# A graph attention layer on one core: adjacency in strips of 1024 targets, 24 sources to a code

## The chip, the cores and the metric

The kernel runs on one core of a Trainium2 chip. The metric is device time in microseconds, the median of several runs of the whole program. TensorE is called PE here (PEld is its weight load), VectorE DVE, ScalarE ACT, GpSimd POOL and SyncE SP.

## What is computed

There are N = 8192 nodes with 128 features. `adj` is a dense float32 matrix of 8192 x 8192 zeros and ones (268 MB), `adj[s, m] = 1` where source s feeds target m. It holds the diagonal and about four other sources for each target.

```python
h = relu(layernorm(x))
h_prime = (h @ weight.T).reshape(n, 4, 32)
alpha_src = sum(h_prime * att_src, -1); alpha_dst = sum(h_prime * att_dst, -1)
C = alpha_src[None, :, :] + alpha_dst[:, None, :]
tau = adj.T[..., None] * exp(maximum(0.2 * C, C))
z = einsum('mnh,nhf->mhf', adj.T[..., None] * tau / tau.sum(1, keepdims=True), h_prime)
out = x + z.reshape(n, 128) + bias
```

## The kernel before

The kernel reads the whole matrix once and keeps of it only lists of sources. Targets come in 64 tiles of 128, handled as 32 pairs; so do sources, in 64 tiles.

*Node table.* First `x` is loaded, normalised and projected on PE, four tiles at a time (`turn`, `project`, `keep_half`), and the rows of 132 numbers (alpha_src and h_prime) are written to `node_table` in HBM, each row 528 bytes. ACT and DVE each copy one half of every group.

*Loads.* SP issues the adjacency (`load`, L311 to L320). One load is 16 source tiles by 256 targets, 2 MB, so each row segment is 1 KB; four loads make a pair of target tiles. There are eight ring buffers, and a load waits until the one two before it has landed. The last pair is loaded tile by tile in segments of 512 bytes (L341).

*Codes.* For each source tile and target tile, `pack` (L442) loads the 128 x 128 adjacency block into PE as weights, read as the upper bf16 halves of the floats, and multiplies it by `pack_w`, whose eight columns hold powers of two. The result, in `ps_codes` in PSUM, is for each target one number per 16 sources: a code whose bits are the adjacency. A target has 512 codes, nearly all zero.

*Search.* On DVE, `find_codes` (L732) waits for the four packs of its pair and finds the 16 largest codes of each target, in two rounds of eight, with MAX8, FIND_INDEX8 and MATCH_REPLACE8 over 512 columns. `decode` takes up to three sources out of each code and counts them. `list_edges` gives each source of the tile a place among up to 768 edges, by a prefix sum on PE (`offsets`) and two comparisons, `of_target`. `spread` (L473) copies the lists to the edges by matmul, ACT copies them out of PSUM to `edge_rows` (`keep_edges`), and `pick_sources` makes the indices.

*Edges.* POOL gathers the table's rows by twelve indirect DMAs a pair (`gather`, L384). DVE adds the logits, ACT takes the exponential, DVE multiplies (`logits`, `weigh`), PE sums per target (`sum_edges`, L488), DVE divides and adds `x` (`finish`), and ACT stores.

*Order.* Every engine has its own hand-written order of slots, one per pair of tiles; inside `slots` (L277) most run in a loop. In slot q PE packs the loads of pair q+1 while DVE works on pair q: `find_codes` and `decode` of q, `pick_sources` of q-1, `finish` of q-3, `logits` and `weigh` of q-2, `list_edges` of q. If a code has more than three sources, or a target or tile too many, a dense path is taken at the end; with this data it isn't.

Of the kernel before, what the change touches and what calls it, by code (L numbers as in the profile page):

```python
# [26 lines left out]
PACK = 16  # L28
GPT = P // PACK
# [5 lines left out]
PAIR = 2  # L35
LEAST = 2.0 ** -126
# [4 lines left out]

class Steps:


    def __init__(self, sem, total, q, before=0):
        self.sem, self.base, self.n = sem, q * total + before, 0
# [6 lines left out]
    def wait(self, engine, n=None):  # L53
        engine.wait_ge(self.sem, self.base + (self.n if n is None else n))


def const_layout(n_codes):

    widths = [("before", P), ("slot", SLOTS), ("edge_of", BLOCKS), ("pack", GPT)]
    at, cols = 0, {}  # L60
    for name, w in widths:
        cols[name] = (at, at + w)
        at += w
    return cols, at


def gat_kernel(nc, x, adj, weight, att_src, att_dst, bias, eye, consts, edges, masks, out, force_dense=False):
    N, F = x.shape
    T = N // P
    PAIRS = T // PAIR  # L70
# [4 lines left out]
    CODES = N // PACK  # L75
    PG = 4
    GROUPS = T // PG
    RING = 8
    CHUNKS = RING // PAIR
    CT = T // CHUNKS  # L80
    HALVES = CHUNKS // PAIR
# [7 lines left out]
    IN_FLIGHT = 2  # L89
    X_PARTS = 4  # L90
    assert CODES == 512 and LW * 3 <= 512

    cols, n_const = const_layout(CODES)
    table = nc.dram_tensor("node_table", (N, ROW), F32, kind="Internal").ap()

    with ExitStack() as ctx:  # L96
# [6 lines left out]
        def sem(name):  # L103
# [3 lines left out]
        ring = sb("ring", [P, RING, CT, PAIR * P])  # L107
# [5 lines left out]
        pack_w = sb("pack_w", [P, GPT], BF16)  # L113
        att_col = sb("att_col", [P, 2])
        alpha_dst = sb("alpha_dst", [P, T, HEADS])
        codes_left = sb("codes_left", [P, PAIR, CODES])
# [32 lines left out]
        z_last = codes_left[:, 0, 0:PAIR * F].rearrange("p (b f) -> p b f", f=F)  # L149
# [7 lines left out]
        x_norm = of_target[:, :, 0:PG * P].rearrange("p u (a f) -> p u a f", f=F)  # L157
        spare = edge_rows[:, 1].rearrange("p a b -> p (a b)")
        h_T = spare[:, 0:2 * PG * P].rearrange("p (u n) -> p u n", u=2)
# [7 lines left out]
        table_rows = [gathered_all[:, w * PG:(w + 1) * PG, 0:ROW] for w in range(2 * NB // PG)]  # L167
        table_rows += [ap[:, 0:PG * ROW].rearrange("p (a c) -> p a c", c=ROW) for ap in
                       (codes_left[:, :, :].rearrange("p b c -> p (b c)"),
                        edge_rows[:, 0, 8:NB, :].rearrange("p n c -> p (n c)"))]  # L170
        ROW_BUFFERS = len(table_rows)
        CODES_ROWS, EDGES_ROWS = ROW_BUFFERS - 2, ROW_BUFFERS - 1


        ring_flat = ring[:, :, :, :].rearrange("p a b c -> p (a b c)")
# [24 lines left out]
        ps_codes = psum("ps_codes", [P, 2, PAIR, CODES])  # L200
        ps_edge = psum("ps_edge", [P, 2, 512])
# [3 lines left out]
        def edge_view(ap):  # L205

            return ap[:, :, 0:3 * LW].rearrange("p k (b c) -> p k b c", c=LW)


        names = (  # L210

            "waits_held weights_in consts_in pack_ready "

            "att_zeroed att_ready projection_ready projection_kept moments_ready root_ready root_done rstd_ready "
            "normed turned relued projected rows_kept halves_kept rows_free biased "

            "codes_free decode degree_ready offset_done lists_done first_found of_target_ready edges_spread edges_kept "

            "place_steps idx_ready gathered0 gathered1 gathered_last logit_added logit_ready tau_ready tau_masked weighted "
# [11 lines left out]
        LAST_GATHERED = ["gathered1", "gathered_last"]  # L231
# [9 lines left out]
        def keep_half(copy, g, w, k):  # L241

            got = ps_edge[:, k, 0:2 * EXT].rearrange("p (a c) -> p a c", c=EXT)
            rows = table_rows[w][:, 2 * k:2 * k + 2, :]
            copy(rows, got[:, :, 0:ROW])  # L245
            at_tile = g * PG + 2 * k
            dst = alpha_dst[:, at_tile:at_tile + 2, :] if isinstance(g, int) else alpha_dst[:, bass.ds(at_tile, 2), :]
            return copy(dst, got[:, :, ROW:EXT])

        def lagged(i, u, lag):  # L250

            n = u - lag
            return i + n // 2, n % 2

        def tile_blocks(part):

            return slice(0, NB) if part is None else slice(part * BLOCKS, (part + 1) * BLOCKS)

        def tiles_of(part):

            return slice(0, PAIR) if part is None else slice(part, part + 1)

        def sums_of(part):

            if part is None:
                return ps_sum[:, 0:PAIR * VAL]
            return ps_edge[:, part, 0:VAL]

        def tile_chunk(k):

            return ring[:, k].rearrange("p t m -> p (t m)").rearrange("p (t m) -> p t m", m=P)

        def waited(engine):

            engine.sem_inc(S["waits_held"], 1)

        def slots(engine, slot, first, last, even_from, even_to):  # L277

            for s in range(first, even_from):
                slot(s // 2, s % 2, s)  # L280
            with engine.Fori(even_from // 2, even_to // 2) as i:
                for u in range(2):
                    slot(i, u, None)
            for s in range(even_to, last):
                slot(s // 2, s % 2, s)
# [773 lines left out]
```

## Time and profile before

| what | value |
|---|---|
| runs | 970.18 us median, 969.82 to 974.89, three runs |
| profiled execution | span 975.5 us |
| busy | PE 503.8 us (52%), PEld 474.4 (49%), DVE 654.8 (67%), ACT 85.5 (9%), POOL 471.7 (48%) |
| DMA | 303.87 MB in all, mean 311 GB/s |
| adjacency loads | x128, 2048 KB each, 13.4 us from issue to landing |
| granted clock of TensorE | 0.671 of full speed |

The busy shares are means over the span. The profiled execution's own time is its span; no other figure is given for it, and it lies above all three timed runs. "Issue to landing" holds for two loads in flight at once.

### The profile page before, as it was taken

To read this page: it belongs to the slowest core of one execution; us is meant where nothing else is said; L and a number is where in the kernel's file an instruction comes from. 1 tells how busy PE (TensorE), PEld (TensorE's weight loads), DVE (VectorE), ACT (ScalarE), POOL (GpSimd) and SP (SyncE) were. 2 spreads that over 40 slices of the span, in tenths; PEclk is the share of its full clock that TensorE was granted. 3 is DMA by queue.
4 is the path that set the end of the run, shared out by engine and by line. 5 is a ranking of instruction groups with operands and counts; after the bars stand their busy time and mean duration, and the time that the engine had idled before them with its cause. 6 is when DMAs were issued, how large, how long until landed. Compare 5 with 4: busy or idle time off the path is not lost.

```text
span 975.5 us, 17813 instructions
## 1 busy us (share of the span) xinstructions
PE 503.8 (52%) x5897; PEld 474.4 (49%) x5897; DVE 654.8 (67%) x2282; ACT 85.5 (9%) x150; POOL 471.7 (48%) x420
## 2 busy tenths in 40 slices
PE   0553445564555555556555455555655555544543
PEld 0453334454555545556555355555555544534443
DVE  5543877766766677666567677767676667776573
ACT  1131010000000000000000000000000000000000
POOL 0363074645555444444555544444555544544563
PEclk9997557767755565575667665557566676567676
DMA  8999999999999999999999999999999999999821
GB/s 242 335 290 248 331 340 339 336 344 333 339 343 341 345 341 327 331 340 344 321 329 345 342 342 344 339 337 341 334 337 338 345 344 341 335 331 234 209 50 34
DMA packets 298392, 303.87 MB, mean 311 GB/s; under 512 B 10472, under 2 KB 290056, under 8 KB 298369
## 3 DMA queue, kind: packets, MB, share of 16 engines
q1 hardware_dynamic: 276080, 273.31, 91.3%
q0 software_dynamic: 13568, 26.08, 8.5%
q10 hardware_dynamic: 8720, 4.20, 1.5%
q8 instruction: 12, 0.20, 0.1%
q14 instruction: 12, 0.09, 0.0%
HBM read 299.25 MB, written 8.52 MB: 315 GB/s over the span
## 4 chain that ended last, share of the span: by engine, by line
DMA 89%; issue 3%; SPq 3%; POOL 3%; DVE 2%; PE 0%; POOLq 0%; ACT 0%; DVEq 0%
DMA ring<-in_adj 87%; POOL gathered L384 3%; DMA gathered<-node_table,src_idx 1%; SPq L296 1%; SPq L319 1%; SPq L298 0%; PE ps_edge L488 0%; SPq L306 0%; DVE top_at L759 0%; DVE top_at L748 0%; DVE codes_left L750 0%; DVE top_code L744 0%; POOLq L96 0%; DVE top_code L755 0%; PE ps_codes L442 0%
## 5 line engine op out<-in xcount | busy, mean ns | idle before, releaser
L384 POOL DMA_INDIRECT gathered<-node_table,src_idx x384 | 438.5, 1142 | 430.4 <-DVE src_idx L878 293.6
L488 PE MATMUL ps_sum<-gathered,edge_rows 128*128 128x132 f32 x744 | 161.7, 410 | 128.0 <-DVE gathered L904 128.0
L488 PEld LDWEIGHTS ps_sum<-gathered,edge_rows 128*128 128x128 f32 x744 | 155.0, 316 | 130.8 <-DVE gathered L904 130.8
L473 PE MATMUL ps_edge<-lists,of_target 128*128 128x149 f32 x768 | 175.9, 404 | 40.1 <-ACT edge_rows L599 33.9
L473 PEld LDWEIGHTS ps_edge<-lists,of_target 128*128 128x128 f32 x768 | 158.2, 280 | 49.5 <-issue 43.1
L442 PE MATMUL ps_codes<-pack_w,ring 128*128 128x8 bf16 x3968 | 121.7, 167 | 97.1 <-DMA ring<-in_adj 97.0
L442 PEld LDWEIGHTS ps_codes<-pack_w,ring 128*128 128x128 bf16 x3968 | 117.8, 101 | 107.2 <-DMA ring<-in_adj 105.0
L744 DVE MAX8 top_code<-ps_codes 128x8 f32<-128x512 f32 x64 | 41.6, 690 | 163.6 <-PE ps_codes L442 162.5
L599 ACT COPY edge_rows<-ps_edge 128x894 f32<-128x894 f32 x64 | 57.9, 904 | 547.6 <-PE ps_edge L473 547.6
L464 PE MATMUL ps_misc<-degree,const_sb 128*128 128x2 f32 (+1 forms) x66 | 19.0, 358 | 126.0 <-DVE degree L820 126.0
L464 PEld LDWEIGHTS ps_misc<-degree,const_sb 128*128 128x128 f32 x66 | 16.3, 306 | 129.0 <-DVE degree L820 122.6
L848 DVE SCALAR_TENSOR_TENSOR of_target<-edge_no_sb,edge_end,of_target 128x768 f32<-128x768 uint16 x64 | 65.1, 1018 | 2.3
L904 DVE TENSOR_TENSOR gathered<-gathered 128x1536 f32<-128x1536 f32 (+1 forms) x33 | 56.4, 1709 | 1.1
L755 DVE MAX8 top_code<-codes_left 128x8 f32<-128x512 f32 x64 | 41.3, 685 | 5.0 <-DVE codes_left L750 3.7
L748 DVE FIND_INDEX8 top_at<-top_code,ps_codes 128x8 uint32<-128x512 f32 x64 | 43.4, 690 | 0.0
L759 DVE FIND_INDEX8 top_at<-top_code,codes_left 128x8 uint32<-128x512 f32 x64 | 43.1, 685 | 0.0
L750 DVE MATCH_REPLACE8 codes_left<-top_code,ps_codes 128x512 f32<-128x512 f32 x64 | 43.1, 680 | 0.0
L845 DVE TENSOR_SCALAR of_target<-edge_no_sb,lists 128x768 f32<-128x768 uint16 x64 | 39.5, 617 | 1.1
L369 POOL TENSOR_TENSOR x_all<-x_all,edge_rows 128x512 f32 x16 | 20.5, 1280 | 28.3 <-DVE of_target L705 27.9
L605 ACT ACTIVATE tau<-logit 128x48 f32<-128x48 f32 (+1 forms) x33 | 8.0, 242 | 257.8 <-DVE logit L891 257.8
L416 PE MATMUL ps_sum<-lists,of_target 128*128 128x128 f32 x32 | 6.1, 321 | 31.7 <-issue 21.6
L245 DVE COPY gathered<-ps_edge 128x264 f32<-128x264 f32 x12 | 5.2, 432 | 23.8 <-PE ps_edge L425 23.8
(115 smaller groups left out, 446.0 us busy)
## 6 DMA issues: line engine op xcount, KB each, us to landing
ring<-in_adj SPq DMA_DIRECT2D x128, 2048.0 KB, 13.4
gathered<-node_table,src_idx POOLq DMA_INDIRECT x384, 2.6
out<-z_out ACTq DMA_DIRECT2D x31, 128.0 KB, 7.4
node_table<-gathered POOLq DMA_DIRECT2D x12, 264.0 KB, 9.4
node_table<-codes_left POOLq DMA_DIRECT2D x2, 264.0 KB, 9.5
node_table<-edge_rows POOLq DMA_DIRECT2D x2, 264.0 KB, 9.1
lists<-in_eye SPq DMA_DIRECT2D x4, 64.0 KB, 3.4
edge_no_sb<-in_edges SPq DMA_DIRECT2D x1, 192.0 KB, 4.4
```

The source lines that it names most:

```text
L384: pool.indirect_dma_start(gathered[:, u, b, 0:ROW], None, table[:, :], bass.IndirectOffsetOnAxis(src_idx[:, u, b:b + 1], 0), bounds_check= ...
L442: last = pe.matmul(ps_codes[:, u, b, at_code:at_code + GPT], halves[:, t, b, :, 1], pack_w[:, :], start=True, stop=True)
L473: last = pe.matmul(ps_edge[:, e // 3, (e % 3) * LW:(e % 3 + 1) * LW], of_target[:, b, e * P:(e + 1) * P], lists[:, u, b, :], start=True, s ...
L488: last = pe.matmul(sums[:, b * VAL:(b + 1) * VAL], edge_rows[:, u, block, C_HOT:LW], gathered[:, u, block, HEADS:], start=(e == 0), stop=( ...
L599: nc.scalar.copy(edge_rows[:, u, b * BLOCKS:(b + 1) * BLOCKS, :].rearrange("p (k b) c -> p k b c", k=2), edge_view(ps_edge)).then_inc(S["e ...
L744: st.mark(v.max(first[b], codes[b]))
L748: st.mark(v.max_index(top_at[:, b, 0:TOP], first[b], codes[b]))
L750: last = v.match_replace(codes_left[:, b, :], first[b], codes[b], 0.0)
L755: st.mark(v.max(second[b], codes_left[:, b, :]))
L759: st.mark(v.max_index(top_at[:, b, TOP:SLOTS], second[b], codes_left[:, b, :]))
L848: v.scalar_tensor_tensor(of_target[:, b, :], edge_no, edge_end[:, b:b + 1], of_target[:, b, :], ALU.is_lt, ALU.mult).then_inc(S["of_target ...
L904: v.tensor_tensor(rows, rows, weight_of.unsqueeze(3).to_broadcast([P, count, HEADS, FO]), ALU.mult).then_inc(S["weighted"], 1)
```

## The change

The adjacency is cut into twelve strips of target tiles: six of eight tiles (1024 targets), three of four, one of two, two of one. A load of a wide strip is three source tiles by 1024 targets, 1.5 MB, with segments of 4 KB; 22 loads make a strip. In the narrower strips a load covers more source tiles and has segments of 2 KB, 1 KB and 512 bytes. The ring has seven buffers of 1.5 MB, with three loads in flight.

A code now holds 24 sources, eight partitions of each of three source tiles: PE adds the three products in PSUM, with a table of 16 columns per source tile of the three. A target has 352 codes instead of 512. ACT copies the codes of every four loads from PSUM to `codes` in SBUF, which holds two wide strips. DVE searches there, and only when the whole strip is in: sparse work on a strip goes on while the next one is loaded and packed. The node table is built in groups of three tiles, with the three rows of a partition side by side, and its groups go whole to ACT or to DVE. `ps_edge` is doubled. All loops but those of the dense path are written out.

```diff
-PACK = 16
-GPT = P // PACK
+SETS = 3
+BYTE = 8
+GPT = P // BYTE
+WIDE = 8
+STRIPS = (8, 8, 8, 8, 8, 8, 4, 4, 4, 2, 1, 1)
+IN_FLIGHT = 3
...
+def plan_strips(T, triples):
+    strips, loads, at = [], [], 0
+    for s, w in enumerate(STRIPS):
+        strips.append((at, w))
+        step = SETS * (WIDE // w)
+        for first in range(0, T, step):
+            loads.append((s, first, min(step, T - first)))
+        at += w
...
-    RING = 8
+    RING = 7
+    LOAD = SETS * WIDE * P
+    LOADS_A_UNIT = 4
+    UNIT = LOADS_A_UNIT * WIDE * GPT
+    CODE_TILES = 2 * WIDE
...
-    IN_FLIGHT = 2
...
-        ring = sb("ring", [P, RING, CT, PAIR * P])
+        ring = sb("ring", [P, RING, LOAD])
+        codes = sb("codes", [P, CODE_TILES, CODES])
-        ps_codes = psum("ps_codes", [P, 2, PAIR, CODES])
-        ps_edge = psum("ps_edge", [P, 2, 512])
+        ps_codes = psum("ps_codes", [P, 2, UNIT])
+        ps_edge = psum("ps_edge", [P, 2, 2, 512])
...
+        slot_loads = [[] for _ in groups]
+        for s in range(len(strips) - 1):
+            own = [i for i in range(G) if groups[i][2] == s]
+            todo = list(range(first_load[s + 1], first_load[s + 2]))
+            for n, i in enumerate(own):
+                slot_loads[i] = todo[len(todo) * n // len(own):len(todo) * (n + 1) // len(own)]
+        def parts(i):
+            own = slot_loads[i]
+            a = -(-len(own) // 2)
+            b = min(len(own), a + 1)
+            return own[:a], own[a:b], own[b:]
...
+            for q, (s, first, n) in enumerate(loads):
+                k = q % RING
+                tile0, w = strips[s]
+                if q >= RING:
+                    sp.wait_ge(ring_used[k], q // RING)
+                if q >= IN_FLIGHT:
+                    before_it = q - IN_FLIGHT
+                    sp.wait_ge(ring_in[before_it % RING], 16 * (before_it // RING) + 16)
+                sp.dma_start(ring[:, k, 0:n * w * P].rearrange("p (t m) -> p t m", m=w * P),
+                             adj[first * P:(first + n) * P, tile0 * P:(tile0 + w) * P]
...
+            def pack(q):
...
+                if q == q0 and n >= 2:
+                    pe.wait_ge(S["codes_kept"], n - 1)
+                pe.wait_ge(ring_in[k], 16 * (q // RING) + 16)
...
+                for b in range(w):
+                    for t in range(count):
...
+                        last = pe.matmul(to[:, b, at_code:at_code + GPT], halves[:, t, b, :, 1], pack_w[:, set_no, :],
+                                         start=(set_no == 0), stop=(set_no == SETS - 1 or t == count - 1))
...
+            def keep_codes(n):
...
+                act.wait_ge(ring_used[q1 % RING], q1 // RING + 1)
...
+                nc.scalar.copy(codes[:, code_slots(tile0, w), code0:code0 + n_codes], unit_psum(n)
+                               ).then_inc(S["codes_kept"], 1)
...
+            def find_codes(i):
...
+                dve.wait_ge(S["codes_kept"], units_through[groups[i][2]])
```

On PE, in a slot in the middle of the program (`ps_misc` is the prefix sum, `ps_sum` the sums, `ps_edge` the spread). Before:

```order
L464 MATMUL ps_misc<-degree,const_sb 128x2 [waits lists_done,degree_ready]
L442 MATMUL ps_codes<-pack_w,ring 128x8 [waits ring_in1]
L442 MATMUL ps_codes<-pack_w,ring 128x8 x31
L480 REGISTER_ALU
L488 MATMUL ps_sum<-gathered,edge_rows 128x132 [waits z_scaled,weighted]
L488 MATMUL ps_sum<-gathered,edge_rows 128x132 x11
L442 MATMUL ps_codes<-pack_w,ring 128x8 [waits ring_in2]
L442 MATMUL ps_codes<-pack_w,ring 128x8 x31
L442 MATMUL ps_codes<-pack_w,ring 128x8 [waits ring_in3]
L442 MATMUL ps_codes<-pack_w,ring 128x8 x31
L470 ISA
L473 MATMUL ps_edge<-lists,of_target 128x149 [waits edges_kept,of_target_ready]
```

and now:

```order
L473 MATMUL ps_misc<-degree,const_sb 128x2 [waits lists_done,degree_ready]
L463 MATMUL ps_codes<-pack_w,ring 128x16 [waits ring_in3,codes_kept]
L463 MATMUL ps_codes<-pack_w,ring 128x16 x23
L496 MATMUL ps_sum<-gathered,edge_rows 128x132 [waits z_scaled,weighted]
L496 MATMUL ps_sum<-gathered,edge_rows 128x132 x11
L463 MATMUL ps_codes<-pack_w,ring 128x16 [waits ring_in4]
L463 MATMUL ps_codes<-pack_w,ring 128x16 x23
L463 MATMUL ps_codes<-pack_w,ring 128x16 [waits ring_in5]
L463 MATMUL ps_codes<-pack_w,ring 128x16 x23
L484 MATMUL ps_edge<-lists,of_target 128x149 [waits edges_kept,of_target_ready]
L484 MATMUL ps_edge<-lists,of_target 128x149 x5
L484 MATMUL ps_edge<-lists,of_target 128x149 [waits edges_kept,of_target_ready]
```

The order of the steps is kept; five or six packs of 24 stand where four of 32 stood, three of them ahead of the prefix sum, and some wait for ACT's copies (`codes_kept`) too.

On DVE, the search of a pair. Before:

```order
L744 MAX top_code<-ps_codes 128x8 [waits ring_used3,ring_used2,ring_used0,ring_used1]
L744 MAX top_code<-ps_codes 128x8
L748 MAX_INDEX top_at<-top_code,ps_codes 128x8 [waits decode]
L748 MAX_INDEX top_at<-top_code,ps_codes 128x8
L750 MATCH_REPLACE codes_left<-top_code,ps_codes 128x512 x2
L755 MAX top_code<-codes_left 128x8 [waits codes_free]
```

and now:

```order
L731 MAX top_code<-codes 128x8 [waits codes_kept,of_target_ready]
L731 MAX top_code<-codes 128x8
L734 MAX_INDEX top_at<-top_code,codes 128x8 [waits decode]
L734 MAX_INDEX top_at<-top_code,codes 128x8
L737 MATCH_REPLACE codes<-top_code,codes 128x352 [waits decode]
L737 MATCH_REPLACE codes<-top_code,codes 128x352
L740 MAX top_code<-codes 128x8 [waits decode]
```

The search reads SBUF, waits for ACT's copies instead of PE's packs, is 352 wide, and has one more wait, since MATCH_REPLACE now writes where MAX_INDEX reads.

## Rows read from the trace of the kernel before

**Rows 1.** The page, part 2: 40 slices of 24.4 us, DMA share and GB/s.

```profile
DMA  8999999999999999999999999999999999999821
GB/s 242 335 290 248 331 340 339 336 344 333 339 343 341 345 341 327 331 340 344 321 329 345 342 342 344 339 337 341 334 337 338 345 344 341 335 331 234 209 50 34
```

**Rows 2.** The page, part 4: the chain that ended last, by engine and by line.

```profile
DMA 89%; issue 3%; SPq 3%; POOL 3%; DVE 2%; PE 0%; POOLq 0%; ACT 0%; DVEq 0%
DMA ring<-in_adj 87%; POOL gathered L384 3%; DMA gathered<-node_table,src_idx 1%; SPq L296 1%; SPq L319 1%; SPq L298 0%; PE ps_edge L488 0%; SPq L306 0%; DVE top_at L759 0%; DVE top_at L748 0%; DVE codes_left L750 0%; DVE top_code L744 0%; POOLq L96 0%; DVE top_code L755 0%; PE ps_codes L442 0%
```

**Rows 3.** Waits of DVE, 200 to 800 us: engine line <- releaser: us in total, times, longest.

```profile
DVE top_code L744 <- PE ps_codes L442: 130.9, 22, 8.8
```

**Rows 4.** The chain in order of time, its first adjacency load: start, us, what.

```profile
19.41 0.39 SPq L319
```

**Rows 5.** The chain in order of time, later: start, us, what.

```profile
97.02 13.27 DMA ring<-in_adj
...
829.54 14.41 DMA ring<-in_adj
...
849.68 20.64 DMA ring<-in_adj
```

**Rows 6.** By stretch: us, PE, PEld, DVE, ACT, POOL busy, clock, DMA share, GB/s.

```profile
14.00:17.00 3.00, 0.00 (x0) 0.00 (x0) 2.58 (x14) 0.00 (x0) 0.00 (x0) 1.00 1.06 290
...
76.00:89.00 13.00, 3.43 (x52) 3.02 (x49) 1.47 (x6) 1.90 (x6) 6.13 (x6) 0.80 1.05 252
103.00:122.00 19.00, 9.87 (x117) 9.34 (x118) 16.66 (x65) 1.81 (x2) 0.00 (x0) 0.59 1.07 343
345.50:354.00 8.50, 2.82 (x62) 2.43 (x61) 7.43 (x39) 0.90 (x1) 0.00 (x0) 0.77 1.08 340
354.00:372.00 18.00, 11.04 (x116) 10.43 (x113) 9.69 (x24) 0.36 (x2) 13.72 (x12) 0.59 1.07 338
895.00:900.00 5.00, 1.57 (x34) 1.43 (x34) 4.21 (x27) 0.00 (x0) 0.00 (x0) 0.61 0.92 215
```

**Rows 7.** DVE in order of time: start, us, what [idle before <-releaser].

```profile
313.90 1.30 DVE L744 MAX8 top_code<-ps_codes 128x8 f32<-128x512 f32 x2 [5.57 <-PE ps_codes L442]
...
325.41 0.17 DVE L862 TENSOR_TENSOR place<-const_sb,edge_rows 128x12 f32<-128x12 f32 x1
...
331.40 0.15 DVE L832 COPY lists<-ps_misc 128x2 f32<-128x2 f32 x1
...
334.11 1.02 DVE L848 SCALAR_TENSOR_TENSOR of_target<-edge_no_sb,edge_end,of_target 128x768 f32<-128x768 uint16 x1
```

**Rows 8.** Groups by line and shape: busy us, mean ns | idle before.

```profile
L384 POOL DMA_INDIRECT gathered<-node_table,src_idx x384 | 438.5, 1142 | 430.4 <-DVE src_idx L878 293.6 <-issue 136.8
...
L599 ACT COPY edge_rows<-ps_edge 128x894 f32<-128x894 f32 x64 | 57.9, 904 | 547.6 <-PE ps_edge L473 547.6
...
L748 DVE FIND_INDEX8 top_at<-top_code,ps_codes 128x8 uint32<-128x512 f32 x64 | 43.4, 690 | 0.0
...
L814 DVE MAX8 lists<-bit_at 128x8 f32<-128x48 f32 x64 | 10.4, 203 | 4.8
```

**Rows 9.** Weight loads of PE, 309 to 332 us: start, us, what.

```profile
309.52 0.96 PEld L442 LDWEIGHTS ps_codes<-pack_w,ring 128*128 128x128 bf16 x32
...
317.87 2.98 PEld L473 LDWEIGHTS ps_edge<-lists,of_target 128*128 128x128 f32 x12 [1.42 <-issue]
320.76 1.20 PEld L442 LDWEIGHTS ps_codes<-pack_w,ring 128*128 128x128 bf16 x32
...
331.54 5.11 PEld L488 LDWEIGHTS ps_sum<-gathered,edge_rows 128*128 128x128 f32 x24 [4.66 <-DVE gathered L904]
```

**Rows 10.** Weight loads of PE, the last loads: start, us, what.

```profile
885.37 0.90 PEld L442 LDWEIGHTS ps_codes<-pack_w,ring 128*128 128x128 bf16 x32 [4.11 <-DMA ring<-in_adj]
...
930.71 0.94 PEld L455 LDWEIGHTS ps_codes<-pack_w,ring 128*128 128x128 bf16 x32 [5.19 <-issue]
```

**Rows 11.** DVE in order of time, from 884 us: start, us, what.

```profile
934.38 0.70 DVE L744 MAX8 top_code<-ps_codes 128x8 f32<-128x512 f32 x1 [0.17 <-DVE of_target L848]
```

More of the change, by code:

```diff
@@ L255, in tile_blocks @@
[L255 to L285, printed above, removed]
+        units, unit_of = [], {}
+        first_load = [min(q for q in range(len(loads)) if loads[q][0] == s) for s in range(len(strips))] + [len(loads)]
@@ new lines, in keep_rows, with kept_through, gathers @@
+        def keep_rows(copy, g):
+            n = len(triple_tiles(g))
+            got = ps_edge[:, g // 2 % 2, g % 2, 0:n * EXT].rearrange("p (a c) -> p a c", c=EXT)
+            copy(table_rows[g % ROW_BUFFERS][:, 0:n, :], got[:, :, 0:ROW])
+            return copy(alpha_dst[:, g * SETS:g * SETS + n, :], got[:, :, ROW:EXT])
+        def kept_through(g):
+            return g // 2 + 1, (g + 1) // 2
+        def gathers(i, u):
+            return sum(groups[j][1] for j in range(u, i + 1, 2)) * BLOCKS
@@ L288, in _, with span @@
+        def span(i):
+            tile0, count, _ = groups[i]
+            return i % 2, tile0, count
         @block.sync
@@ L770, in levels, with decode @@
+            def decode(i):
+                u, tile0, count = span(i)
+                tiles = slice(0, count)
+                if i >= 2:
+                    dve.wait_ge(S["edges_spread"], groups[i - 1][0])
                 def levels(ap):
@@ L797, in decode @@
                 st.wait(dve)
-                for b in both:
+                for b in range(count):
                     st.mark(v.scalar_tensor_tensor(cand[:, b], bit[:, :, b, :], 0.0, cand_raw[:, :, b, :],
@@ L825, in decode, with list_edges @@
                 v.tensor_tensor(over_bits[:, tiles, :], over_bits[:, tiles, :], rest[:, BITS - 1, tiles], ALU.max)
-            def list_edges(i, u, part=None):
-                q, n, tiles = 2 * i + u, part or 0, tiles_of(part)
-                both = range(tiles.start, tiles.stop)
-                dve.wait_ge(S["offset_done"], q + (1 + n))
+            def list_edges(i):
+                u, tile0, count = span(i)
+                tiles = slice(0, count)
+                dve.wait_ge(S["offset_done"], i + 1)
                 v.tensor_copy(lists[:, u, tiles, C_OFF], ps_misc[:, tiles])
```

768 lines of the change are left out of this document (332 added, 436 removed).

## Prediction

> **What bounds the kernel now.** I read the slices first. From slice 5 to slice 36 the DMA digit is 9 and the rate stays near 340 GB/s, while PE, DVE and POOL are busy 52, 67 and 48% of the span: a stream sets the pace, not an engine [rows 1]. The chain that ended last agrees: 87% of it is one line, the adjacency loads into `ring` [rows 2]. DVE's waits say the same from the consumer's side: 22 times between 200 and 800 us it waited for the packed codes, 130.9 us in all [rows 3]. The chain in order of time gives the price of the stream: from the step at 97.02 to the one at 829.54 there are 54 steps of two loads each, so 732.5 / 108 = 6.78 us per 2 MB load and 27.1 us per pair of target tiles (four loads) [rows 5].
>
> Is the stream bound by bytes or by descriptors? Three stretches tell [rows 6]. `x`, in rows of 512 bytes, came in at 290 GB/s, which is 18.1 GB/s for each of 16 engines or 28.3 ns per row. The adjacency alone, in rows of 1 KB, ran at 343 GB/s, 47.8 ns per row. If time is a fixed part plus bytes, 512 bytes more cost 19.5 ns and the fixed part is 8.8 ns. This line gives 87 ns for 2 KB and 165 ns for 4 KB (398 GB/s). It is drawn through two points and extended fourfold, so it is the weak term. Its ends: 156 ns if nothing is fixed (420 GB/s), 191 ns if 343 GB/s is a ceiling in bytes.
>
> The Trainium skill bears on this in DMA: Bandwidth & Descriptors, section on the iDMA fabric: a lone core's load stream of 4 KiB rows measured 408.7 GB/s. With it the wide rows would be 160 ns, an estimate, some 15 us less in the end than below. The same page's section on where 436 GB/s comes from names about 358 GB/s as the HBM share of a core, 183 ns by an estimate and 55 us more than below. The 343 GB/s of the trace lies under both, so it doesn't choose between them.
>
> **The change part by part.**
>
> *Row width.* Six strips of 1024 targets are read in 4 KB rows, three of 512 in 2 KB rows, one of 256 in 1 KB rows and the last two tiles in 512-byte rows. Each strip is 8192 rows, 512 per engine: 84.5 us, 44.5 us, 24.5 us; for the two last tiles I take the four 512-byte loads of now, from 885.4 to 930.7, 45 us [rows 10]. To each pair of tiles belong gathers and a store. Their price is what is left of 27.1 us after four loads at 128 x 47.8 ns each (24.5 us): 2.65 us. They stay as they are.
>
> *First strip.* No sparse work starts before 33.5 MB are in. First issue at 19.4 us [rows 4], then 84.5 us, 3 us for the tail of `x` and the constants, and the 4.3 MB of node table written meanwhile. For the table the lower end is its bytes at 343 GB/s, 12.6 us; the upper end adds that the rate now drops to 291 on average over slices 2 to 4 (73 us, another 11 us) [rows 1, 6]. The table's rows grow from 528 bytes to three at once, so I take 15 us, near the lower end. Landed at 122 us. Building the table hides under this: now it is done by about 93 us.
>
> *Five more wide strips*, with four pairs of sparse work under each: 5 x (84.5 + 4 x 2.65) = 475.5 us. Landed at 597.5 us.
>
> *A pair of tiles on DVE.* Now 313.90 to 335.13, 21.2 us, after which it idles for the codes [rows 7]. The ten 512-wide searches of a pair become 352 wide. A search costs 203 ns at 48 columns and 690 at 512 [rows 8], 1.05 ns a column, so ten save 1.7 us; one added wait takes back 0.15. 19.7 us. Beside it runs a loop through PE: 24 weight loads of the sums 5.1 us, two packs of 24 at 0.03 us each 1.5, two spreads 6.0 (the 1.4 us that the second waits for ACT goes, since `ps_edge` is doubled), ACT's copy 0.9 [rows 8, 9], then DVE from picking sources to the end of weighing 6.0 [rows 7], and some 0.7 us of hand-overs. 20.2 us, which I take. It is under the 23.8 us that DMA needs per pair of a wide strip, so DVE and PE are hidden there and DMA is hidden nowhere.
>
> *The taper.* While DVE works on the last wide strip (four pairs), only half as many bytes are asked for, so from 597.5 us DVE leads: 1 us to pack and copy, 11 pairs x 20.2 = 222 us, one single tile 12.5 us (half the searches and list work), 833 us. DMA has by then landed three strips of 44.5, then 24.5 and 45 us, and some 9 pairs' gathers, 24 us: 597.5 + 133.5 + 24.5 + 45 + 24 = 824.5 us. The two are close. 833 us.
>
> *The end.* The last tile is searched from 934.38 and the span ends at 975.5: 41.1 us [rows 11], 40.2 with five shorter searches. Sum: 873 us.
>
> *Edits at nothing.* ACT gets 49 copies of codes, at most 512 columns: 0.9 us x 512/894 gives 0.5 us each [rows 8], under an engine 9% busy; uncovered they would be 25 us. Packs stay 4096, 16 columns wide instead of 8; the weight load, 0.03 us each, covers that [rows 9]. If it didn't, 8 more columns at a few ns each would still be at most 3 us of PE per pair. POOL's twelve gathers of a pair take 12 x 1.3 = 15.6 us [rows 8], under 20. Unrolling removes the loops' register work; between 843.95 and 849.68 the chain has a hole of 5.7 us where the loop ends [rows 5], which DVE's lead covers now. Nothing for it.
>
> The profiled execution of before has a span of 975.5 us, 5.3 above the median of the runs, 970.18. With the same distance: 873 - 5 = 868 us.
>
> **The rivals.**
>
> *A chain of compute per pair* (20%). 20.2 us has no slack for waits that the rows don't show: packs that stand behind sums on PE hold up the ring, whose spare room falls from six landed loads of 6.8 us to four of 4 us, 16 us. PE's longest gaps between packs are now 7 us and, around the sums, about 10 [rows 9]. If each pair takes 24.2 us: 122 + 31 x 24.2 + 12.5 + 40 = 925, less 5: 920 us. For it: that loop is nearly as long as DVE's own work. Against it: all three engines are half idle.
>
> *A ceiling in bytes* (13%). With gathers in 528-byte rows running the rate is 338 GB/s and without them 340 [rows 6], as if bytes counted and rows didn't. Then a wide strip takes 98 + 10.6 us and the first one lands at 135 us: 135 + 5 x 108.6 = 678 us; the others add 147 + 24.5 + 45 us and 24 us of gathers, 918.5; one more for the last pack and 40.2 for the end, less 5: 955 us. What is left of the gain is the missing starvation at 76 to 97 us and the loop's end. Against it: the 290 GB/s of `x`, which then needs a reason of its own.
>
> *Slower: wide rows cost more than the line says* (5%). Adjacency rows of 512 bytes, 32 KB apart, ran at 215 GB/s where dense rows of 512 bytes ran at 290 [rows 6]: the pattern has a price, factor 1.35. Each per cent on the 4 KB rows costs 5.1 us (six strips of 84.5). It decides from 20% (198 ns, 331 GB/s): 873 + 102 = 975. At 1.35: 873 + 177, less 5: 1045 us. Against it: 1 KB rows with the same distances already reach 343, and the 512-byte loads also show a DMA share of only 0.92. The Trainium skill's page DMA: Bandwidth & Descriptors, section on latency and other measured facts, has such a loss for row pitches of 2 MiB and up between partitions; here that pitch is 32 KB, and no run shows it.
>
> That the change doesn't do what it says would be a code with more than three sources, or a row overflowing its 16 slots, which starts the dense path. With about five sources per target in 352 codes I hold that under 1% and count it with the slower.
>
> **How the numbers follow.** The likeliest case, DMA for six strips and then DVE, has 62%: 868 us, between 835 (4 KB rows at 156 ns and DVE at 19.7) and 905. The range 835 to 935 takes in the compute chain at 920; outside remain the ceiling, the slower case and a little on the fast side. Some 0.5% is what a measurement of this kernel tells from no change. Faster by more than that: 62 + 20 and ten of the 13 points of the ceiling, 92%; within it 3%; slower 5%.
>
> **What would show it.** Right: 395 to 400 GB/s of DMA from 130 to 600 us, strips 95 us apart, DVE waiting for codes once per strip; from 600 us on DVE without waits for codes and the DMA rate below its top; searches at 520 ns; first search at about 123 us. Wrong: 343 GB/s in wide strips (a ceiling), or SP waiting for `ring_used` and pairs of 24 us with DMA idle between (a compute chain), or less than 331 GB/s with a DMA share of 1 (wide rows dear).

## The result, and the profile after

| | before | after |
|---|---|---|
| median of the runs | 972.53 us (four runs beside after) | 877.69 us (877.12 to 878.52, four runs) |
| span of the profiled execution | 975.5 us | 876.7 us (its time 878.52) |
| DMA in all | 303.87 MB, mean 311 GB/s | 304.82 MB, mean 348 GB/s |

The ratio is 0.9032, with a 95% interval of 0.8998 to 0.9067. The forecast was 868 us, the range 835 to 935: faster as expected, and 9.7 us above the likeliest time.

The page of after, parts 2 and 4, answers to [rows 1, 2]. A slice is 21.9 us here.

```profile
DMA  8999999999999999999999999999997999999111
GB/s 232 399 392 402 401 396 408 395 395 389 400 394 398 390 403 394 400 372 397 393 400 396 368 396 396 398 365 383 376 320 251 353 377 378 345 285 254 43 44 30
DMA 68%; DVE 11%; issue 7%; POOL 6%; PE 4%; SPq 2%; ACT 1%; POOLq 0%; ACTq 0%; DVEq 0%
```

The DMA digit is 9 as before, but the rate is near 395 GB/s where it was 340. Before's dip in slices 3 and 4 (290 and 248 GB/s) is gone; in its place stands one at slice 31 (251 GB/s, digit 7), where the stream waits for compute. The share of DMA in the chain fell from 89 to 68%: the rest is for the most part DVE, POOL and PE in the narrow end of the strips.

By stretch, after (us, PE, PEld, DVE, ACT, POOL busy, clock, DMA share, GB/s), to be set beside [rows 6]:

```profile
130.00:200.00 70.00, 34.48 (x512) 33.13 (x512) 48.16 (x181) 9.44 (x13) 30.90 (x29) 0.60 1.03 399
300.00:400.00 100.00, 56.59 (x767) 54.99 (x766) 70.39 (x257) 11.67 (x19) 58.81 (x53) 0.70 1.02 390
...
588.00:832.00 244.00, 128.74 (x1604) 125.79 (x1603) 204.78 (x754) 30.50 (x49) 157.46 (x136) 0.69 0.93 308
832.00:877.00 45.00, 18.11 (x92) 17.18 (x90) 20.47 (x87) 2.50 (x5) 22.19 (x21) 0.65 0.15 36
```

Three stretches read differently. In the wide strips DMA is full and DVE works 70 of 100 us. From 588 to 832 us DMA is at 308 GB/s and DVE works 84% of the time. POOL is busy 157.5 of these 244 us, and 37.5 us more go into the 0.3 us that it takes from one gather to the next, so it is occupied 80% of the time too. Behind 832 nothing is full.

DVE in order of time, after: the first search of strips of eight tiles, and the searches of the last two strips, of one tile each. These rows are the ruler for everything below.

```profile
120.50 0.95 DVE L731 MAX8 top_code<-codes 128x8 f32<-128x352 f32 x2 [8.82 <-ACT codes L574]
211.38 0.95 DVE L731 MAX8 top_code<-codes 128x8 f32<-128x352 f32 x2 [7.68 <-ACT codes L574]
...
493.43 0.95 DVE L731 MAX8 top_code<-codes 128x8 f32<-128x352 f32 x2 [6.53 <-ACT codes L574]
587.59 0.95 DVE L731 MAX8 top_code<-codes 128x8 f32<-128x352 f32 x2 [6.63 <-ACT codes L574]
...
815.65 0.53 DVE L731 MAX8 top_code<-codes 128x8 f32<-128x352 f32 x1
831.56 0.53 DVE L731 MAX8 top_code<-codes 128x8 f32<-128x352 f32 x1
```

Six first searches from 120.50 to 587.59 give 93.4 us per strip. Each stands behind a wait of 6.5 to 8.8 us: the sparse work of a strip is done before the next is in. The searches at 815.65 and 831.56 are single tiles and have no wait: there DVE is late, not the codes.

Waits, after (engine line <- releaser: us in total, times, longest), to be set beside [rows 3]: DVE over the span, then DVE and SP from 588 to 832 us.

```profile
DVE top_code L731 <- ACT codes L574: 49.7, 8, 8.8
DVE place L835 <- ACT edge_rows L607: 31.1, 12, 6.1
DVE logit L859 <- DMA gathered<-node_table,src_idx: 30.0, 15, 3.6
DVE lists L810 <- PE ps_misc L473: 25.9, 12, 3.5
...
DVE logit L859 <- DMA gathered<-node_table,src_idx: 15.8, 8, 3.6
DVE top_code L731 <- ACT codes L574: 13.0, 3, 6.6
...
SPq L359 <- DMA ring<-in_adj: 123.2, 33, 7.1
SPq L360 <- PE ps_codes L463: 30.0, 11, 12.9
```

The wait for codes fell from 130.9 us in 22 pieces, counted over 600 us only, to 49.7 in eight. SP's 30.0 us for the packs are the sum over the whole span too: it never waits for them in wide strips. In the narrow end DVE's longest wait is for gathers, 15.8 us, ahead of the 13.0 us for codes.

From the page, part 5 (costliest groups: busy us, mean ns, then idle time ahead), after, beside [rows 8]:

```profile
L405 POOL DMA_INDIRECT gathered<-node_table,src_idx x384 | 435.3, 1134 | 316.8 <-DVE src_idx L851 209.3
...
L731 DVE MAX8 top_code<-codes 128x8 f32<-128x352 f32 x64 | 30.6, 518 | 50.6 <-ACT codes L574 49.7
L574 ACT COPY codes<-ps_codes 128x512 f32<-128x512 f32 (+4 forms) x49 | 26.5, 540 | 258.4 <-PE ps_codes L463 258.4
```

A search takes 518 ns (690 before), a copy of codes 540, and a gather what it took.

### The profile page after: what moved, and what is told of

It reads as the page before. It is cut to its first block, busy times and chain, and to the rows that moved or that the text cites. A ratio compares the mean times of both kernels' runs of the same rounds, so it can differ in the third digit from the quotient of the medians.

```text
span 876.7 us, 16042 instructions
## 1 busy us (share of the span) xinstructions
PE 454.6 (52%) x5897; PEld 435.1 (50%) x5897; DVE 621.5 (71%) x2272; ACT 110.3 (13%) x195; POOL 473.7 (54%) x432
## 2 busy tenths in 40 slices
DMA packets 127330, 304.82 MB, mean 348 GB/s; under 512 B 11351, under 2 KB 45175, under 8 KB 127248
## 4 chain that ended last, share of the span: by engine, by line
DMA 68%; DVE 11%; issue 7%; POOL 6%; PE 4%; SPq 2%; ACT 1%; POOLq 0%; ACTq 0%; DVEq 0%
DMA ring<-in_adj 64%; POOL gathered L405 6%; DMA gathered<-node_table,src_idx 4%; PE ps_sum L496 4%; SPq L340 1%; DVE gathered L876 1%; DVE top_at L734 1%; DVE codes L737 1%; DVE top_at L743 1%; DVE of_target L822 1%; DVE top_code L731 1%; DVE top_code L740 1%; PE ps_codes L463 0%; DVE of_target L820 0%; SPq L342 0%
## 5 line engine op out<-in xcount | busy, mean ns | idle before, releaser
L463 PE MATMUL ps_codes<-pack_w,ring 128*128 128x16 bf16 x4096 | 131.1, 173 | 248.7 <-DMA ring<-in_adj 248.5
L484 PE MATMUL ps_edge<-lists,of_target 128*128 128x149 f32 x768 | 118.1, 316 | 0.0
L484 PEld LDWEIGHTS ps_edge<-lists,of_target 128*128 128x128 f32 x768 | 112.7, 212 | 0.0
L731 DVE MAX8 top_code<-codes 128x8 f32<-128x352 f32 x64 | 30.6, 518 | 50.6 <-ACT codes L574 49.7
L574 ACT COPY codes<-ps_codes 128x512 f32<-128x512 f32 (+4 forms) x49 | 26.5, 540 | 258.4 <-PE ps_codes L463 258.4
L394 POOL DMA_DIRECT2D node_table<-gathered x22 | 16.1, 734 | 45.9 <-ACT alpha_dst L317 24.5
L390 POOL TENSOR_TENSOR x_all<-x_all,edge_rows 128x384 f32<-128x384 f32 (+1 forms) x22 | 23.8, 1082 | 28.2 <-DVE of_target L700 28.2
L700 DVE TENSOR_SCALAR of_target<-x_all,edge_rows 128x128 f32<-128x128 f32 x64 | 32.1, 567 | 2.8 <-PE ps_misc L433 2.4
L743 DVE FIND_INDEX8 top_at<-top_code,codes 128x8 uint32<-128x352 f32 x64 | 32.4, 519 | 0.0
L734 DVE FIND_INDEX8 top_at<-top_code,codes 128x8 uint32<-128x352 f32 x64 | 32.4, 518 | 0.0
L737 DVE MATCH_REPLACE8 codes<-top_code,codes 128x352 f32<-128x352 f32 x64 | 32.1, 509 | 0.0
```

Source lines behind the costliest of these rows:

```text
L463: last = pe.matmul(to[:, b, at_code:at_code + GPT], halves[:, t, b, :, 1], pack_w[:, set_no, :], start=(set_no == 0), stop=(set_no == SETS ...
L484: last = pe.matmul(ps_edge[:, t % 2, e // 3, (e % 3) * LW:(e % 3 + 1) * LW], of_target[:, b, e * P:(e + 1) * P], lists[:, u, b, :], start= ...
L731: st.mark(v.max(first[b], own[b]))
L734: st.mark(v.max_index(top_at[:, b, 0:TOP], first[b], own[b]))
L737: st.mark(v.match_replace(own[b], first[b], own[b], 0.0))
L743: st.mark(v.max_index(top_at[:, b, TOP:SLOTS], second[b], own[b]))
```

## The experiments

After's own time was taken again beside three of them (e9): 878.49 us. Where a text below says that something costs so much, it is against 877.7 to 878.5 us.

### Rows of 1 KB and of 2 KB (e1, e2)

The prediction's weak term was a line through two points. These two runs keep the strips, the codes, the lag and what every engine computes, and cut only SP's loads into pieces of 256 targets, and of 512 (the counts that the waits look for are adapted):

```diff
-                sp.dma_start(ring[:, k, 0:n * w * P]..., adj[..., tile0 * P:(tile0 + w) * P]...)
+                piece = min(w, 2)
+                for a in range(0, w, piece):
+                    sp.dma_start(ring[...][:, :, a * P:(a + piece) * P],
+                                 adj[..., (tile0 + a) * P:(tile0 + a + piece) * P]...)
```

with `min(w, 4)` in the second.

> The changed kernel, with each load of a wide strip issued as four DMAs of 256 targets, so that rows are 1 KB again (strips of four tiles: two DMAs). Bytes, buffers, order, searches are those of the change. If row width makes the gain (47.8 ns per 1 KB row, 165 ns per 4 KB row): a wide strip takes 98 + 11 us instead of 93.4 measured, the first search comes 13 us later, the last wide strip some 90 us later, and the time is 945 to 965 us, with 340 to 345 GB/s in the wide strips. If the gain came from three loads in flight, from the shorter searches or from the written-out loops instead: 875 to 885 us and 395 GB/s.

> The same with two DMAs of 512 targets, rows of 2 KB. By the line through two points a 2 KB row takes 87 ns: a wide strip 4 x 512 rows per engine and strip quarter, 89 us instead of 84.5, so 5 us more per strip, 27 us in all, 900 to 910 us at 378 GB/s without gathers. If a row's cost does not lie on a line (a ceiling reached already at 2 KB): 878 us. If descriptors below 4 KB are all as slow as 1 KB ones: 955 us.

Measured: e1 958.69 us (957.88 to 960.99), ratio to before 0.9852 (0.9816 to 0.9888). e2 907.92 us (906.54 to 908.97), ratio 0.9328 (0.9294 to 0.9363). By stretch, e1:

```profile
300.00:400.00 100.00, 44.51 (x648) 42.59 (x649) 67.36 (x243) 9.01 (x15) 54.76 (x48) 0.65 1.09 345
```

and e2:

```profile
300.00:400.00 100.00, 51.42 (x736) 49.21 (x736) 71.46 (x265) 12.21 (x19) 52.96 (x48) 0.71 1.05 375
```

The line of the prediction said 343, 378 and 398 GB/s for 1, 2 and 4 KB; the stretch shows 345, 375 and 390, and others of the same strips up to 399. A strip took 106.5 us in e1, from first searches at

```profile
345.04 0.95 DVE L737 MAX8 top_code<-codes 128x8 f32<-128x352 f32 x2 [8.51 <-ACT codes L580]
452.91 0.95 DVE L737 MAX8 top_code<-codes 128x8 f32<-128x352 f32 x2 [8.06 <-ACT codes L580]
560.06 0.95 DVE L737 MAX8 top_code<-codes 128x8 f32<-128x352 f32 x2 [8.26 <-ACT codes L580]
```

and the one at 134.11, and 97.9 us in e2. Both results lie within what was expected. So in the changed kernel the wide row is worth 958.7 - 877.7 = 81 us, most of the 95 that the change gained. It is the row and not the size of a DMA: e1's loads of 384 KB ran at 345 GB/s and before's of 2 MB at 338 beside gathers and 343 without [rows 6], all in 1 KB rows.

With rows of 1 KB, all else that the change did, 24 sources to a code, narrower searches, the lag, the third load in flight and the unrolling, is worth 972.0 - 958.7 = 13 us together. The split depends on the order in which one counts: the third load in flight alone is 6 us with the rows of before and 28 us with wide rows, as the next runs show.

### Loads in flight: two, three, and three in the kernel before (e3, e4, e5)

The change also raised `IN_FLIGHT` from 2 to 3, and the prediction gave that nothing. The edits are the constant alone: 2 and 4 in after, 3 in before.

> The changed kernel with two loads of 1.5 MB in flight instead of three. If the stream is bound by the DMA engines and not by the wait between landing and the next issue: within 1% of 878 us. If the third load in flight carries part of the gain: each of the 132 wide loads loses up to a microsecond or two of gap, 900 us and more, with a lower DMA share.

> The kernel before with three loads of 2 MB in flight. The row width theory says no change, 970 us and 340 GB/s, since 1 KB rows take 47.8 ns whatever the depth. If depth is what lifted the rate: towards 900 us.

> After with four strip loads in flight where it has three (IN_FLIGHT 4). Going from two to three gave 28 us (905.6 to 877.7). Theory A, what a second load leaves open is a gap of the queue in front of each load (with two loads, each engine runs dry of descriptors before the next load's are there), and the third closes it: the DMA share in wide strips is already at or above 1 and the four-tile rows cost what the 4 KB row law says, so the fourth gives at most 5 us: 872 to 879. Theory B, rows go faster the more bytes wait (latency of the reads shared by more of them): the rate goes on rising, strips of 91 us instead of 93.4, and 855 to 868 us.

Measured: e3 905.56 us (904.14 to 908.1), ratio 0.9318 (0.928 to 0.9355). e4 965.76 (964.68 to 967.2), ratio 0.993 (0.991 to 0.995). e5 880.26 (877.6 to 880.96), ratio 0.9061 (0.9038 to 0.9085). By stretch, e3:

```profile
130.00:200.00 70.00, 32.87 (x486) 31.81 (x486) 46.63 (x189) 8.81 (x12) 25.15 (x24) 0.58 1.01 381
300.00:400.00 100.00, 52.63 (x736) 50.81 (x736) 70.25 (x257) 11.38 (x19) 55.78 (x50) 0.67 1.00 380
```

The first strip's search comes at 124.67 and the sixth's at 612.77: 97.6 us per strip against 93.4. Of e3's two cases the first, within 1% of 878 us, is out, and the second holds, 900 us and more with a lower DMA share: **the third load in flight is worth 28 us**, a third of what the wide row gives. The page's DMA issues (KB each, median us from issue to landing) for loads of wide strips, e3:

```profile
ring<-in_adj SPq DMA_DIRECT2D x165, 1536.0 KB, 9.3
```

the same of after:

```profile
ring<-in_adj SPq DMA_DIRECT2D x165, 1536.0 KB, 13.4
```

and of e5:

```profile
ring<-in_adj SPq DMA_DIRECT2D x165, 1536.0 KB, 17.2
```

The step from two to three adds 4.1 us of landing time and the step from three to four 3.8, about one load each. The fourth only lengthens the queue: e5's strips are 93.3 us, its rates 400, 393 and 399 GB/s where after has 399, 390 and 399. Strips and rates are those of theory A of e5, and the 91 us strips of theory B are out; the time itself, 880.26, is 1.3 us above A's upper end and not to be told from after's. In before a third load gave 0.7%, 6.3 us less or 0.05 us a load, while in e3 the missing one costs 4.2 / 22 = 0.19 us a load. The two kernels differ in the size of a load (2 MB over 6.1 us, 1.5 MB over 4.0) and in rows per load (2048 and 384); which of these makes the difference was not tried. Nor is the picture behind theory A shown, an engine that runs dry between two loads: e3's DMA share is still 1.00 to 1.01. So why two are not enough stays open. What is shown is that two of these loads run at 376 to 381 GB/s and three at 390 to 399.

### Room in the ring (e6)

```diff
-    RING = 7
+    RING = 5
```

> After with a ring of 5 tiles instead of 7 (3 of them in flight, so 2 landed and waiting to be packed instead of 4). If room in the ring only matters in the taper, where SP waited 30 us on the packs, the wide strips stay at 93 to 94 us each and the time is 878 to 895. Rival: the lag of TensorE, which is busy with the sparse work's sums between packs, uses the room in wide strips too: SP waits on PE there, strips of 96 us and more, 895 to 930 us.

Measured: 881.67 us (881.22 to 882.73), ratio 0.9087 (0.9068 to 0.9106). Strips stay at 93.2 us; SP's wait for the packs rose from 30.0 us to 63.4, of which 57.0 lie behind 587 us and none between 130 and 587 (from 600 to 650 us the rate is 320 GB/s, after had 376). 3 to 4 us are lost for two buffers fewer. The prediction's rival of a compute chain let PE's packs hold up the stream: they do, but in the narrow end alone, and at a price far below its 52 us.

### DVE's searches as long as before (e7)

`codes` is 512 columns wide again, the last 160 zero, so a search costs 685 ns and not 518:

```diff
-        codes = sb("codes", [P, CODE_TILES, CODES])
+        codes = sb("codes", [P, CODE_TILES, 512])
...
+            v.memset(codes[:, :, CODES:], 0.0)
```

> After with the codes kept 512 wide, the last 160 columns zeros, so that each search costs what it did in the kernel before (690 ns instead of some 518): 512 searches of 172 ns more, 88 us of DVE in all, 1.38 us for each of the 64 tiles. Theory A (mine), the wide strips are set by the DMA alone and DVE has 40 of 93 us to spare there, and DVE counts only in the taper, the last 16 tiles and the tail: 22 us more at most, less what it waits there for codes (13 us): 885 to 900, with strips still at 93 to 94 us. Theory B, DVE bounds all of it: 877.7 + 88 = 966. Theory C, DVE bounds nothing even in the taper: 876 to 880.

Measured: 889.46 us (889.05 to 889.71), ratio 0.9163 (0.9144 to 0.9181), 11.8 us more. The added work is not the 88 us of my expectation: that counted eight searches for a tile, and there are five. Five times 167 ns are 0.83 us for a tile, 53 us in all, and DVE's busy time says the same, 677.1 us against 621.5. DVE in order of time, e7:

```profile
121.91 1.29 DVE L732 MAX8 top_code<-codes 128x8 f32<-128x512 f32 x2 [9.35 <-ACT codes L574]
...
588.26 1.29 DVE L732 MAX8 top_code<-codes 128x8 f32<-128x512 f32 x2 [7.28 <-ACT codes L574]
...
844.07 0.69 DVE L732 MAX8 top_code<-codes 128x8 f32<-128x512 f32 x1
```

Up to 588 us nothing changed (93.3 us per strip): in wide strips this work on DVE is free. From there to the last search it is 255.8 us where after had 244.0. Between the two lie 23 tiles, 23 x 0.83 = 19 us of added work, of which 11.8 came through. By stretch, e7 (beside the 204.78 us of DVE in 244 of after):

```profile
588.00:844.00 256.00, 129.60 (x1607) 126.71 (x1607) 223.02 (x753) 30.68 (x50) 156.51 (x137) 0.68 0.89 294
```

The stretch has 18.2 us more of DVE. What did not come through went for the most part into DVE's wait for gathers, 15.8 us in after and now

```profile
DVE logit L860 <- DMA gathered<-node_table,src_idx: 9.7, 8, 3.1
```

So in the narrow end DVE is neither the whole bound nor free: a microsecond on it costs about 0.6. My expectation had 16 tiles there at 1.38 us, 22 us in all, where there are 23 at 0.83, 19 us; that the time lies within its 885 to 900 is in part luck, since the two errors nearly cancel. Theory C, that DVE bounds nothing, is out, and so is theory B.

### The last list sooner (e8)

In after the last tile's edge list on DVE stands behind the logits and the weighing of the pair before it, which wait for gathers; before it stood 9.1 us behind its search [rows 11]. DVE in order of time, after:

```profile
843.96 0.21 DVE L859 TENSOR_TENSOR logit<-gathered,edge_rows 128x48 f32<-128x48 f32 x1 [3.01 <-DMA gathered<-node_table,src_idx]
844.97 1.76 DVE L876 TENSOR_TENSOR gathered<-gathered 128x1536 f32<-128x1536 f32 x1
846.65 0.15 DVE L810 COPY lists<-ps_misc 128x1 f32<-128x1 f32 x1
...
854.77 0.17 DVE L835 TENSOR_TENSOR place<-const_sb,edge_rows 128x6 f32<-128x6 f32 x1 [6.12 <-ACT edge_rows L607]
```

It is 15.1 us from 831.56 to 846.65. The edit, in the last group alone:

```diff
 # DVE, behind pick_sources(i - 1)
+                if i == G - 1:
+                    list_edges(i)
...
-                if i < G:
+                if i < G - 1:
 # PE, ahead of sum_edges(i - 2)
+                if i == G - 1:
+                    for b in range(groups[i][1]):
+                        spread(i, b)
```

> After with the last tile's edge list put right behind its search on DVE, and its spread ahead of the sums of two tiles before on TensorE: in the profile of after the last list stood 15.1 us behind the last search (before: 9.1), behind logits that wait for gathers. If that order is what makes the tail 45.1 us instead of the 40.2 of the kernel before, the last gather starts 3 to 6 us earlier and the time is 872 to 875. Rival: the gathers of the last tile stand behind those of the tile before on POOL, and nothing is gained: 877 to 878.5.

Measured: 876.68 us (872.49 to 878.92), ratio 0.9033 (0.9015 to 0.9051). The profiled execution is the 872.49 one. DVE in order of time, e8:

```profile
830.71 0.53 DVE L735 MAX8 top_code<-codes 128x8 f32<-128x352 f32 x1
...
838.67 0.15 DVE L814 COPY lists<-ps_misc 128x1 f32<-128x1 f32 x1
...
850.10 0.17 DVE L839 TENSOR_TENSOR place<-const_sb,edge_rows 128x6 f32<-128x6 f32 x1 [4.00 <-ACT edge_rows L611]
```

The list moved to 8.0 us behind its search. POOL in order of time, the first of the last tile's six gathers, after and e8:

```profile
856.99 0.99 POOL L405 DMA_INDIRECT gathered<-node_table,src_idx  x1 [4.86 <-DVE src_idx L851]
...
852.32 0.99 POOL L405 DMA_INDIRECT gathered<-node_table,src_idx  x1 [1.45 <-DVE src_idx L855]
```

In after POOL waits 4.86 us for these indices (5.45 in e9), in e8 1.45. From last search to the end of the span (870.7) it is 40.0 us, near the 40.2 of the prediction, where after has 45.1. So the move does in its place what was said of it, in this profile. But this is the fastest of five executions: the other four are 876.6 to 878.9, the median lies just below the rival's 877 to 878.5, and the ratio is that of after. A gain of 4 us in the whole is not shown.

### Other strips at the end (e10, e11), and after again (e9)

```diff
-STRIPS = (8, 8, 8, 8, 8, 8, 4, 4, 4, 2, 1, 1)
+STRIPS = (8, 8, 8, 8, 8, 8, 4, 4, 4, 2, 2)
```

for e10, and `(8, 8, 8, 8, 8, 8, 8, 4, 2, 1, 1)` for e11.

> After, unchanged, for a closer ratio beside the three that differ from it by less than one per cent: 0.9032 of before again, 876 to 880 us.

> After with its last two strips of one tile (512-byte rows, 267 GB/s in the profile of after) as one strip of two tiles (1 KB rows, 344 to 346 GB/s in e1): some 4.5 us less of transfer at the end. Theory A, the end is set by the transfers: the last search comes 4 us earlier at least and the time is about 873. Theory B (mine), the end is set by the sparse work, and a last group of two tiles has 24 gathers, 24 sums and a pair of searches behind its last load instead of 12: the last search earlier by 0 to 5 us and the tail longer by 8 to 14: 880 to 888.

> After with a seventh strip of eight tiles in place of two of four (8 x7, 4, 2, 1, 1): 4 KB rows instead of 2 KB for eight tiles, 4.5 us less of transfer (97.9 in e2 against 93.4), but the seventh strip's first search comes only when all of it is packed, near 681, and 15 tiles of search stand behind it. Theory A, transfers set the end: 873. Theory B, the lag does: 681 and 15 tiles at 9.8 (work alone) to 10.45 us (as measured in the taper) and a tail of 45: 873 to 884, and the codes no longer awaited.

Measured: e9 878.49 us (876.67 to 879.99), ratio 0.9022 (0.8994 to 0.905). e10 879.69 (878.44 to 880.63), 0.9029 (0.9002 to 0.9056). e11 887.74 (884.86 to 889.57), 0.9115 (0.9086 to 0.9144). DVE in order of time, e11:

```profile
681.96 0.95 DVE L731 MAX8 top_code<-codes 128x8 f32<-128x352 f32 x2 [7.35 <-ACT codes L574]
...
839.86 0.53 DVE L731 MAX8 top_code<-codes 128x8 f32<-128x352 f32 x1
```

e11 has the shorter transfers and is slower by 9 us: the seventh wide strip is in at 682 as worked out, and the 157.9 us from there to the last search are compute, with no wait for codes between. Theory B holds, but its upper end of 884 was 4 us too low. e10 comes out between its theories, 1.2 us above e9, no difference. (The expectation gave its last pair 24 gathers; it has 12, a single tile six.) Its last search, of a pair, starts 13.9 us before after's (817.63 against 831.56) and what it gains there the two tiles behind it take back. The strips of the change are better than e11's and as good as e10's.

### Both edits of the end (e12)

> The two edits of e8 and e10 together: last strips of 2 and 2 tiles, and the last group's edge list and spread ahead of the weighing and the sums of groups before it. In e10's profile the last pair's list stands 15.1 us behind its search (832.69 and 817.63), behind a weigh that ends 832.5. If that order costs the 4 to 5 us that e8's profile shows, they come off e10's 879.7: 874 to 876, the lowest of all. Rival: what the last list no longer waits for, the gathers of the pair before it on POOL hold back instead, and it is 878 to 880 again, and e8's lower profile was one of its luckier runs.

Measured: 881.21 us (878.75 to 882.51), ratio 0.9071 (0.9044 to 0.9097). The rival holds, with a time 1 us above its upper end. POOL in order of time, e12, first and last of 24 gathers, twelve for each of the last two pairs:

```profile
830.67 0.99 POOL L405 DMA_INDIRECT gathered<-node_table,src_idx  x1 [4.72 <-DVE src_idx L855]
831.97 1.38 POOL L405 DMA_INDIRECT gathered<-node_table,src_idx  x1 [0.30 <-issue]
...
863.74 1.00 POOL L405 DMA_INDIRECT gathered<-node_table,src_idx  x1 [0.30 <-issue]
```

and e12's waits of POOL from 829 to 866 us:

```profile
POOL gathered L405 <- issue: 7.0, 23, 0.3
POOL gathered L405 <- DVE src_idx L855: 4.7, 1, 4.7
```

From 830.67 on POOL issues gathers without waiting for any engine, most of them 1.30 us apart. The last pair's indices are written at 844.1, and POOL comes to its first gather, the thirteenth, at 848.2. An earlier list can't shorten this. It didn't even bring the indices sooner: the list stands 11.0 us behind its search instead of e10's 15.1, but the indices 25.3 us behind it where e10 has 25.4. All this holds for a last pair. With a single last tile, as in after, POOL does wait for the last indices, and what an earlier list is worth there the runs don't tell from nothing. None of the versions tried beats after; the nearest, e5, e8 and e10, can't be told from it.

## Why the prediction was right, and where the 9.7 us are

The mechanism is the forecast one, DMA for six strips and then compute. By its own steps, in the profiled execution:

| step | predicted | measured |
|---|---|---|
| first search | 123 us | 120.50 |
| five more wide strips | 475.5 us | 467.1 |
| to the search of the last tile | 234.5 us | 244.0 |
| last search to the end of the span | 40.2 us | 45.1 |
| span | 873 us | 876.7 |
| from the span to the median | -5 us | +1.0 |

*Row width: right.* The fixed part of 8.8 ns and 19.5 ns per 512 bytes, read from two stretches of before, held at 2 and 4 KB within 1 to 2%, given three loads in flight. The ceiling in bytes (13%) is refuted by 399 GB/s, and so is the slower case, that wide rows have a price of their own. Its factor of 1.35 for rows 32 KB apart isn't one either: the same 512-byte rows of `adj` that ran at 215 GB/s in before ran at 290 in e3, the rate of dense `x`. Of the two figures of the Trainium skill that the prediction cited from DMA: Bandwidth & Descriptors, the 408.7 GB/s of a stream of 4 KiB rows (section iDMA fabric) is near what this trace shows (390 to 399, with gathers and stores beside it), and the HBM share of about 358 GB/s (section Where 436 GB/s comes from) isn't a bound for this lone core.

*First strip and wide strips: right, 11 us on the fast side.* At 165 ns a row the five strips hold the 2.65 us per pair for gathers and store almost fully: 93.4 us against 95.1. But the rate rests on a term that the prediction had at nothing, the third load in flight. With two it would have been 97.6 us per strip and 905.6 us. The prediction read the row law from before, where two loads fill the queues but for 0.7%, and applied it to loads a quarter smaller without asking whether two would; had the change kept two, the forecast of 868 would have been 38 us off, with the right cause. That it had three was luck for the forecast.

*Pairs in the narrow end: the term mis-sized most.* Eleven pairs took 228.1 us (587.59 to 815.65), 20.7 each, of which 6.4 us in all are two more waits for codes, which the step "from 597.5 us DVE leads" had excluded. That leaves 20.2 for a pair, the figure taken. The single tile, put at 12.5 us, took 15.9. The 20.2 is right in size and in part by luck, for neither of the two loops that it was worked out from has the gathers in it. In the profile's chain from 588 to 832 us POOL's gathers are 19.5%, their landing 13.5%, and the 0.3 us or more ahead of each gather another 17%: half of the way, where all of DVE's lines together make 35%. So not DVE alone leads, but a ring of POOL, DMA, DVE and PE. e7 fits that: of work added to DVE about 0.6 is passed on. POOL and PE were not lengthened by themselves, so their prices stay open. The rival of a compute chain at 24.2 us per pair is refuted, and e6 shows its cause, room in the ring, to be worth 3 to 4 us when two buffers more are gone.

*The end: 4.9 us short.* The prediction carried before's 41.1 us over and took off the shorter searches. That stretch had been written out for before's last slot; in after the last list comes behind a weighing that waits for gathers, 15.1 us behind its search instead of 9.1. e8 brings the 40 us back in its own profile, but not in the median of its runs, so that this order is what the 4.9 us are made of is likely and not shown.

*From span to median: 6 us.* The profiled execution of before was 5.3 us above the median of its runs, and the forecast took that distance over to after, where it is not: its profiled span is 1.0 us below the median. Of the net miss this is the larger part, 6.0 of 9.5 us. The steps up to the span (873.2 before rounding) were only 3.5 us off because 10.9 us too many for DMA met 14.4 too few for compute, and that they cancel is luck: taken by itself the narrow end missed by 9.5 us and the wide strips by 8.4.

*Edits at nothing.* ACT's 49 copies took 540 ns on average and ACT is busy 13%; the searches are 518, 519 and 509 ns (520 said); a weight load of a pack takes 101 ns with 16 columns as with 8, and its matmul 173 ns (167 before). Right as far as the profile tells. One price was read wrong: POOL's gather was put at 1.3 us, but [rows 8] gives (438.5 + 136.8) / 384 = 1.50, 18.0 us for a pair instead of 15.6, close under the 20.2. In after it is 1.41, 16.9 us.

## What to carry to other kernels

For a kernel bound by a stream, fit the time per row on two row widths that its own trace has (fixed part plus bytes) before touching anything else: here that line foretold the 81 us that the row width gave, and with narrow rows the elaborate rest of the change was worth 13. When loads get smaller, ask again how many must be in flight, and try one more and one fewer; it is one constant, and here it was 28 us. When consumers lag by a whole strip, taper the strips at the end, and expect that the end then belongs to a ring of engines, in which a change to one (here DVE) counts only in part. And don't carry the distance of one profiled execution from the median over to another kernel.

## What the runs showed that I had not expected

- Two loads of 1.5 MB in flight reached 376 to 381 GB/s in steady strips, three 390 to 399, four the same. In e3 the records show a DMA share of 1.00 to 1.01 nevertheless: in this kernel a share of one left 3% still to be had.
- The share goes above one by more with narrower rows: 1.09 to 1.10 at 1 KB (e1), 1.05 at 2 KB (e2), 1.02 to 1.03 at 4 KB (after). It is no measure of what room is left; the rate is.
- The one-tile strips' 512-byte rows ran at 267 GB/s (780 to 800 us of after), where before's last tiles in such rows had 215 at a share of 0.92 [rows 6]. I had taken the whole 45 us from there. The third load in flight isn't the reason: in e3, with two, the same strips' rows ran at 290 GB/s (810 to 830 us, share 1.09), and in e4 a third load lifted before's last tiles only from 215 (890 to 925 us) to 228 (876 to 912 us). What holds before's last tiles back was not looked for.
- DVE's normalising of `x` (L700) took 567 ns on average, the same instruction in before 356 (L705). Its median stayed (342 and 339 ns) and its longest went from 1.45 to 2.35 us, so a few are held up. The time is hidden under the first strip; what holds them was not looked for.
